# One-pass F32 phase products replaced by three F32R products on high and low halves

## The edit

The biased keys and queries are no longer kept whole. ScalarE writes their high half (F32R, bank plus bias) and VectorE the low half (bank plus bias minus the high half), which frees the bank. The projection matrix is split into two halves too, once at the start. The phases are then the sum in PSUM of three F32R products, high by high, low by high and high by low, in place of one F32 product. Some small tiles that shared a buffer get buffers of their own.

```diff
--- before.py
+++ after.py
@@ -167,7 +167,7 @@
     order_of = lambda *kinds: Order([s for s in steps if s[0] in kinds], left, tail, first, [s for s in tail if s[0] in kinds and s[0] == "wf"])
     order = order_of(*GEMM)
     out_order = order_of("out")
-    hi_order = order_of("out")
+    hi_order = order_of("k", "q", "out")
     gemm_of = lambda w: ("k" if w < KPAIRS else "q", (w % KPAIRS) // GROUPS, w % GROUPS)
 
     ctx = ExitStack()
...
@@ -179,21 +179,22 @@
 
         whi = {"k": kept.win_hi, "v": kept.wf_hi, "q": sb("wq_hi", [P, KD, D], F32R), "o": sb("wo_hi", [P, KD, D], F32R)}
         wlo = {"k": kept.win_lo, "v": kept.wf_lo, "q": sb("wq_lo", [P, KD, D], F32R), "o": sb("wo_lo", [P, KD, D], F32R)}
-        proj_whole = sb("proj_whole", [P, MAP])
-        columns = sb("columns", [P, 3, KD])
-        bias = {"k": columns[:, 0, :], "q": columns[:, 1, :]}
+        proj_hi = sb("proj_hi", [P, MAP], F32R)
+        proj_lo = sb("proj_lo", [P, MAP], F32R)
+        bias = {"k": sb("bk_col", [P, GROUPS]), "q": sb("bq_col", [P, GROUPS])}
         bv_all = sb("bv_all", [P, D])
         bo_all = sb("bo_all", [P, D])
         ident, ends = kept.ident, kept.ends
         half_power = sb("half_power", [P, 2, TPC])
         eps = sb("eps", [P, 2, TPC])
-        singles = sb("singles", [P, 8])
-        zero, ones_row = singles[:, 0:1], singles[0:PATCHES, 1:2]
+        zero = sb("zero", [P, 1])
+        ones_row = sb("ones_row", [PATCHES, 1])
 
 
         xt_hi = [sb(f"xt_hi{c}", [P, KD, CHUNK], F32R) for c in range(CHUNKS)]
         xt_lo = [sb(f"xt_lo{c}", [P, KD, CHUNK], F32R) for c in range(CHUNKS)]
-        whole = [sb(f"whole{r}", [P, CHUNK]) for r in range(2)]
+        stack_hi = [sb(f"stack_hi{r}", [P, CHUNK], F32R) for r in range(2)]
+        stack_lo = [sb(f"stack_lo{r}", [P, CHUNK], F32R) for r in range(2)]
         v = [sb(f"v{c}", [P, TPC, D]) for c in range(CHUNKS)]
         feat = [*kept.feat, *(sb(f"feat{r}", [P, 2, UNIT]) for r in (2, 3))]
         kv_rows = kept.kv_rows
...
@@ -230,16 +231,18 @@
         in_rows = lambda a: a[:].rearrange("p a b -> p (a b)").rearrange("p (k o) -> p k o", k=KD)
         stage = {"v": in_rows(feat[3]), "k": in_rows(feat[1]), "q": in_rows(feat[2]), "o": res[:, :, 0:D]}
         scratch = sb("scratch", [P, 2, D])
+        pstage = scratch[:, 0, 0:MAP]
         w_in = {m: sem(f"w{m}_in") for m in "vkqo"}
         bias_in, const_in, zeroed, proj_in, scaled = sem("bias_in"), sem("const_in"), sem("zeroed"), sem("proj_in"), sem("scaled")
         w_hi_done = {m: sem(f"w{m}_hi_done") for m in "vkqo"}
         x_part_in, k_part_in = [sem(f"x_part_in{n}") for n in range(KD)], [sem(f"k_part_in{n}") for n in range(KD)]
         x_part_hi, x_part_lo = sem("x_part_hi"), sem("x_part_lo")
         w_split = {m: sem(f"w{m}_split") for m in "vkqo"}
+        proj_hi_done, proj_split = sem("proj_hi_done"), sem("proj_split")
 
         wf_grid, wround, wq, win_stage, x_last = kept.xt_raw, scratch[:, 0, :], scratch[:, 1, :], v[0], v[1]
-        g_res_col = columns[:, 2, :]
-        all_ones = scratch[0:PATCHES, 1, 0:PATCHES]
+        g_res_col = sb("g_res_col", [P, KD])
+        all_ones = sb("all_ones", [PATCHES, PATCHES])
         repeats = sb("repeats", [PATCHES, BATCH])
         spread = scratch[0:PATCHES, 0, :].rearrange("p (b q) -> p b q", b=BATCH)
         equal = scratch[0:PATCHES, 1, :].rearrange("p (b q) -> p b q", b=BATCH)
...
@@ -496,18 +499,20 @@
                     last = pe.matmul(out, left_lo(n), right_hi(n), start=False, stop=(n == KD - 1))
                 return last
 
-            def key_phases(of):
+            def key_phases(hi, lo):
                 for t in range(TPC):
                     tok = slice(t * P, t * P + P)
+                    for n, (st, pr) in enumerate(((hi, proj_hi), (lo, proj_hi), (hi, proj_lo))):
+                        for h in range(HPG):
+                            rows = slice(DH * h, DH * h + DH)
+                            last = pe.matmul(phases[:, h, tok], st[rows, tok], pr[rows, :], start=(n == 0), stop=(n == 2))
+                return last
+
+            def query_phases(hi, lo):
+                for n, (st, pr) in enumerate(((hi, proj_hi), (lo, proj_hi), (hi, proj_lo))):
                     for h in range(HPG):
                         rows = slice(DH * h, DH * h + DH)
-                        last = pe.matmul(phases[:, h, tok], of[rows, tok], proj_whole[rows, :], start=True, stop=True)
-                return last
-
-            def query_phases(of):
-                for h in range(HPG):
-                    rows = slice(DH * h, DH * h + DH)
-                    last = pe.matmul(phases[:, h, :], proj_whole[rows, :], of[rows, :], start=True, stop=True)
+                        last = pe.matmul(phases[:, h, :], pr[rows, :], st[rows, :], start=(n == 0), stop=(n == 2))
                 return last
 
             def batch(i, mode):
...
@@ -524,7 +529,7 @@
                         if s in (("v", 0, 0), ("q", 0, 0)):
                             pe.wait_ge(w_split[kind], KD)
                         if s == ("phase", 0):
-                            pe.wait_ge(scaled, 1)
+                            pe.wait_ge(proj_split, 1)
                         if s == ("kvt", 0):
                             pe.wait_ge(const_in, CONSTS)
                             pe.wait_ge(w_split["o"], KD)
...
@@ -547,8 +552,8 @@
                         w = s[1]
                         freed(order.of(mode, gemm_of(w), s))
                         wait(pe, frac_ready, 2 * (PAIRS_A * own + w))
-                        last = (key_phases if w < KPAIRS else query_phases)(whole[w % 2])
-                        last.then_inc(phase_ready, 1)
+                        fill = key_phases if w < KPAIRS else query_phases
+                        fill(stack_hi[w % 2], stack_lo[w % 2]).then_inc(phase_ready, 1)
                     elif kind == "kv":
                         w = s[1]
                         c, g = w // GROUPS, w % GROUPS
...
@@ -661,6 +666,13 @@
                             f = feat[2 * (w % 2) + p]
                             act.wait_ge(fold_ready, 2 * (PAIRS_A * own + w) + p + 1)
                             act.activation(f[:, 0, :], f[:, 0, :], ACT.Sin, scale=-TWO_PI, bias=HALF_PI).then_inc(feat_ready, 1)
+                    elif kind in ("k", "q"):
+                        _, c, g = s
+                        b = bank[order.ring(mode, s, 2)]
+                        w = (0 if kind == "k" else KPAIRS) + c * GROUPS + g
+                        act.wait_ge(product_done, order.at(i, mode, s) + 1)
+                        wait(act, phase_ready, PAIRS_A * batch_of(i, s) + w - 1)
+                        act.activation(stack_hi[w % 2][:], b[:], ACT.Identity, bias=bias[kind][:, g:g + 1]).then_inc(hi_ready, 1)
                     elif kind == "out":
                         w = s[1]
 
...
@@ -759,11 +771,9 @@
                     elif kind in ("k", "q"):
                         _, c, g = s
                         w = (0 if kind == "k" else KPAIRS) + c * GROUPS + g
-                        dve.wait_ge(product_done, n + 1)
-                        wait(dve, phase_ready, PAIRS_A * own + w - 1)
-                        if mode == "first" and w == 0:
-                            dve.wait_ge(bias_in, BIASES)
-                        dve.tensor_scalar(whole[w % 2][:], b[:], bias[kind][:, g:g + 1], None, ALU.add).then_inc(bank_free, 1)
+                        dve.wait_ge(hi_ready, hi_order.at(i, mode, s) + 1)
+                        dve.scalar_tensor_tensor(stack_lo[w % 2][:], b[:], bias[kind][:, g:g + 1], stack_hi[w % 2][:].bitcast(F32),
+                                                 ALU.add, ALU.subtract).then_inc(bank_free, 1)
                     elif kind == "v":
                         _, c, t = s
                         dve.wait_ge(product_done, n + 1)
...
@@ -849,11 +859,15 @@
             dve.memset(half_power[:, 1, :], 0.5)
             dve.memset(eps[:, 0, :], LN_EPS)
             dve.memset(eps[:, 1, :], RMS_EPS)
-            dve.memset(zero, 0.0)
-            dve.memset(ones_row, 1.0).then_inc(zeroed, 1)
+            dve.memset(zero[:], 0.0)
+            dve.memset(ones_row[:], 1.0).then_inc(zeroed, 1)
             low_parts("k")
             dve.wait_ge(proj_in, 16 * HPG)
-            dve.tensor_scalar(proj_whole[:], proj_whole[:], TURNS, None, ALU.mult).then_inc(scaled, 1)
+            dve.tensor_scalar(pstage, pstage, TURNS, None, ALU.mult).then_inc(scaled, 1)
+            dve.wait_ge(scaled, 1)
+            dve.tensor_copy(proj_hi[:], pstage).then_inc(proj_hi_done, 1)
+            dve.wait_ge(proj_hi_done, 1)
+            dve.tensor_tensor(proj_lo[:], pstage, proj_hi[:].bitcast(F32), ALU.subtract).then_inc(proj_split, 1)
             dve.wait_ge(const_in, CONSTS)
             dve.tensor_copy(lens_f[:], lens_i[:]).then_inc(lens_ready, 1)
             dve.wait_ge(bias_in, BIASES)

...
```

(18 more changed lines are left out.)

## The computation

```python
def _fourier_kernel(x, proj_mat):
    p = jnp.einsum('blhd,dm->blhm', x, proj_mat) / math.sqrt(D_HEAD)
    return jnp.concatenate([jnp.cos(p), jnp.sin(p)], axis=-1) / math.sqrt(D_KMAP)
q = (x @ Wq.T + bq).reshape(Bv, Lv, N_HEAD, D_HEAD)
k = (x @ Wk.T + bk).reshape(Bv, Lv, N_HEAD, D_HEAD)
v = (x @ Wv.T + bv).reshape(Bv, Lv, N_HEAD, D_HEAD)
q_prime = _fourier_kernel(q, proj_mat)
k_prime = _fourier_kernel(k, proj_mat)
kv = jnp.einsum('blhm,blhd->bhmd', k_prime, v)
out = jnp.einsum('blhm,bhmd->blhd', q_prime, kv)
out = out.reshape(Bv, Lv, D_MODEL)
return out @ Wo.T + bo
# then: x = layernorm(x + attention); x = layernorm(x + context part); x = layernorm(x + fp6 linear)
```

## The kernel as it stood

| | |
|---|---|
| time, median of 3 (lowest to highest) | 1665.57 us (1665.48 to 1666.74) |
| profiled execution: time, span | 1666.74 us, 1665.0 us |
| TensorE busy | 1596.8 us (96%) |
| TensorE weight loads | 1109.1 us (67%) |
| VectorE busy | 1188.7 us (71%) |
| ScalarE busy | 1082.9 us (65%) |
| GpSimd busy | 708.3 us (43%) |
| mean granted TensorE clock | 0.984 |

### One profiled run, no edit

One profiled execution on the slowest core, in us unless ns is written; L12 is line 12 of the kernel. 1 busy time (PEld: TensorE's weight loads), 2 busy tenths in 40 slices (PEclk: granted clock), 3 DMA queues, 4 the chain that ended last, 5 costly groups with the idle time before them and its releaser, 6 DMA issues. The chain is left out here.

```text
span 1665.0 us, 29081 instructions
## 1 busy us (share of the span) xinstructions
PE 1596.8 (96%) x10932; PEld 1109.1 (67%) x10932; DVE 1188.7 (71%) x1829; ACT 1082.9 (65%) x1390; POOL 708.3 (43%) x668
## 2 busy tenths in 40 slices
PE   5999999999999999999999999988699999999995
PEld 4755765675676667567656656754478887788884
DVE  5687667658757766776776686788577777777774
ACT  4596677667667766866767776667146655665654
POOL 2033106203411520440341053346268878897886
PEclk8999999999999999999999999999899999999998
DMA  5100202200210220120022022001612222222211
GB/s 169 52 26 1 77 1 77 76 2 26 74 54 1 77 77 1 58 79 18 1 76 77 2 77 76 27 26 51 162 33 82 77 83 82 82 81 77 76 45 57
DMA packets 49170, 95.66 MB, mean 57 GB/s; under 512 B 3552, under 2 KB 3872, under 8 KB 49056
## 3 DMA queue, kind: packets, MB, share of 16 engines
q1 hardware_dynamic: 38944, 76.29, 14.5%
q10 hardware_dynamic: 10112, 17.69, 2.9%
HBM read 60.38 MB, written 33.59 MB: 56 GB/s over the span
## 5 line engine op out<-in xcount | busy, mean ns | idle before, releaser
L750 DVE SCALAR_TENSOR_TENSOR feat<-feat,phases 128x1024 f32<-128x1024 f32 x256 | 300.9, 1217 | 182.0 <-ACT feat L650 181.8
L650 ACT ACTIVATE feat<-phases 128x1024 f32<-128x1024 f32 x256 | 248.4, 1023 | 166.7 <-PE phases L504 130.3
L657 ACT ACTIVATE feat<-feat 128x1024 f32<-128x1024 f32 x256 | 271.8, 1062 | 66.7 <-DVE feat L750 57.8
L377 POOL TENSOR_TENSOR xt_hi<-xt_raw,singles 128x512 fp32r<-128x512 f32 x60 | 69.8, 1192 | 526.2 <-PE bank L496 496.9
L663 ACT ACTIVATE feat<-feat 128x1024 f32<-128x1024 f32 x256 | 256.4, 1044 | 9.7 <-DVE feat L757 8.7
L757 DVE TENSOR_SCALAR feat<-feat 128x1024 int32<-128x1024 int32 x256 | 198.7, 778 | 46.8 <-ACT feat L657 46.3
L390 POOL TENSOR_TENSOR res<-res,bo_all 128x512 f32<-128x512 f32 x60 | 71.1, 1210 | 182.8 <-DMA res<-x 182.2
L591 PE MATMUL kv_sum<-feat,kv_cols 128*32 128x512 f32 x1024 | 124.1, 602 | 0.0
L565 PE MATMUL kv_sum<-feat,v 128*32 128x256 f32 x2048 | 123.8, 382 | 0.0
L494 PE MATMUL bank<-xt_hi,win_hi 128*128 128x512 f32 x256 | 109.1, 426 | 8.8 <-DVE win_lo L699 8.8
L1208 ACT ACTIVATE xs<-xs,shift,rstd 128x512 f32<-128x512 f32 x96 | 71.4, 806 | 67.5 <-POOL shift L1083 67.5
(11 more groups left out here) (196 smaller groups left out, 3602.6 us busy)
## 6 DMA issues: line engine op xcount, KB each, us to landing
normed<-res SPq DMA_DIRECT2D x32, 513.0 KB, 4.3
xt_raw<-xT SPq DMA_DIRECT2D x15, 1024.0 KB, 6.8
res<-x SPq DMA_DIRECT2D x30, 512.0 KB, 4.1
xs<-normed SPq DMA_DIRECT2D x24, 513.0 KB, 3.9
out<-xs ACTq DMA_DIRECT2D x24, 512.0 KB, 2.8
feat<-normed SPq DMA_DIRECT2D x8, 513.0 KB, 3.8
out<-feat ACTq DMA_DIRECT2D x8, 512.0 KB, 2.8
xt_raw<-ctx SPq DMA_DIRECT2D x8, 256.0 KB, 3.5
```

The costliest lines, as they stand in the source:

```text
L650: act.activation(feat[2 * (w % 2) + p][:, 0, :], phases[:, 2 * p:2 * p + 2, :].rearrange("p h n -> p (h n)"), ACT.Identity, bias=ROUND).th ...
L657: act.activation(f[:, 1, :], f[:, 0, :], ACT.Sin, scale=-TWO_PI).then_inc(sin_done, 1)
L750: dve.scalar_tensor_tensor(f[:, 0, :], f[:, 0, :], ROUND, phases[:, 2 * p:2 * p + 2, :].rearrange("p h n -> p (h n)"), ALU.subtract, ALU.s ...
```

## Expected

TensorE was taken as the attention stage's bound. 1665.6 + 109 (keys) - 13 (queries) + 3 (bank) = 1765 us in the dear case, shaded to 1750 us; 1683 us in the cheap one; range 1670 to 1790 us.

## Timing with the edit

Change in run time: +0.77%.

| | before | after |
|---|---|---|
| median time | 1665.57 us | 1678.5 us |
| lowest to highest (5 executions each) | 1663.17 to 1666.74 us | 1674.39 to 1681.06 us |
| span of the profiled execution | 1665.0 us | 1675.7 us |
| ScalarE busy | 1082.9 us | 1150.9 us |
| VectorE busy | 1188.7 us | 1186.5 us |

The ratio is 1.0077, with a 95% interval of 1.0062 to 1.0092: slower by 13 us (0.8%), where 84 us were forecast.

What follows compares the result with a forecast made beforehand.

Steps and rivals of the forecast that it cites:

- what its queue gains lengthens the program almost one for one: Attention stage: TensorE, busy 299.11 of 300 us, is the bound, so time added to its queue lengthens the program about equally.
- The queries' gain: Query phases, 64 units: three F32R rounds take 0.7 us where the present products stream for about 0.9 us, 13 us given back.
- The key term: Key phases, 64 units of 1.10 us: 48 weight loads replace 32, adding 27 us or 109 us by the F32R pace.
- The second: Key phases: F32R no faster than F32 at 128 columns, 2.8 us a unit, +109 us; held somewhat likelier.
- the cheap case: Key phases: 16 more records at the old 26 ns spacing, 1.5 us a unit, +27 us; kernel at 1683 us.
- The later release of the bank: Attention stage: the bank comes free a little later, where TensorE waited 5.6 us in all; 3 us more.
- ScalarE's activation: Attention stage: ScalarE gains 128 activations of 0.60 us between sine and cosine, being busy only 210.69 us of 300.

## Looking back

### Why the prediction was wrong in size and right in direction

The main cause: the kernel became 13 us slower because TensorE, the bound of the attention stage, goes through twelve rounds of four heads for a unit of keys where it went through eight (each F32 product counts as two, one for each of its records), at 0.11 us a round in both kernels. The unit's slot grew from 1.10 to 1.49 us, 64 x 0.39 = 25 us. With the keys alone changed the kernel took 1690.37 us against 1666.32 us, +24 us. The later release of PSUM's banks added about 4 us. More than half of the sum was given back: the queries' slots became 11 us shorter, and a move of tiles in SBUF that came with the change made other products faster by about 8 us.

1. That TensorE bounds the stage, and that what its queue gains lengthens the program almost one for one, held: it is busy 299.11 of 300 us before and 298.13 after. It held in full for time added (25 us of slots gave 24 us), and only in part for time taken away (next point).

2. The queries' gain was put at 13 us: three F32R rounds of 0.23 us in place of one F32 product. The slot fell from 1.07 to 0.90 us, 11 us over 64 units. With the queries alone changed the kernel gained only 2.8 us, as TensorE's waits grew by 9 us in that kernel, mostly for the bank and for the low half that frees it.

3. The key term is the step that failed. Two cases were given: the records go on at the old spacing of 26 ns (1.5 us a unit, +27 us), or F32R streams 128 columns no faster than F32, 0.21 us for a round of four heads (2.8 us a unit, +109 us). The second was held likelier and carried the sum. Measured were 0.11 us a round, 1.49 us a unit and 25 us. The 0.21 us of the kernel before are two rounds, as an F32 product has two records, and its trace could not tell columns from rounds: eight records at 26 ns are 0.21 us, and by the queries' pace (512 columns in about 0.9 us) 128 columns of F32 are 0.22 us. For F32R the two part, and the trace held a pointer that was not followed: wide F32R products follow each other every 0.23 us for 512 columns, so that 128 of them at that rate are 0.06 us, half of the 0.11 us that a round takes. With each key product cut in two halves of 64 columns, the same columns in twice the records, a unit took 2.80 us and the kernel 1763.28 us. Had the columns set the pace, the unit would have stayed near 1.5 us. So the cheap case gave the right size, but its even spacing of 26 ns, like the 19 ns read from the query's eight loads, is an average: four weight loads start within 0.02 us, and the next four 0.11 us after the first four, before the change and after it. The page "TensorE: Matmul & The Clock Gate" of the Trainium skill, section "Wait — 56ns, not 53.3ns?", has a floor of about 25 ns from the start of one product to the start of the next, however narrow the product. The average of 28 ns a record lies near it, but in this trace each product of a round starts at most 8 ns after the one before it (median 3 ns), so the floor does not hold between row groups and does not explain the round. Whether the weight loads or a fixed cost of a round set the 0.11 us stays open.

4. The later release of the bank was put at 3 us. Making the halves while keeping the products of before cost 3.9 us (1670.2 against 1666.32 us), and TensorE's waits grew from 12.7 to 17.3 us in the kernel after. That term was nearly right (3 to 6 us by the interval); ScalarE's activation took 0.67 us and not 0.60, and had the room: it is busy 226.12 us of 300.

5. One term was missing: the move of the tiles. The change regroups small tiles in SBUF, and the token tiles thereby start at a multiple of 64 bytes, where before they started 32 bytes past one. The kernel before with an unused tile of 32 bytes ahead of them took 1656.93 us against 1663.65 us (ratio 0.995, interval 0.9934 to 0.9967), and the kernel after with the same tile lost the gain, at 1688.39 us. Against the kernel before, that one has a ratio of 1.0145 (1.0128 to 1.0162), where the change as it was made has 1.0077: without the move the loss is about 24 us and not 13.

The sum with the measured terms: +25 (keys) - 11 (queries) + 4.6 (waits) - 8 (start address) = +10.6 us, against +10.7 us between the two profiled spans and +12.9 us between the medians. That it meets the spans to 0.1 us is luck. In the profiled executions TensorE ended its last product of the first stage at 1182.7 us before and at 1191.3 us after, 8.6 us later, and the rest of the program, which the change does not touch, took 482.3 and 484.4 us at a mean granted clock of 0.97 and 0.96. The executions of one kernel differ in the same way: of the kernel after, one at a mean clock of 0.986 took 1674.39 us and one at 0.982 took 1681.06 us. A few us between medians and single spans are within that spread. For the kernel after with its tiles shifted back, whose waits are 18.7 us, the sum is +25 - 11 + 6 = +20 us, and its profiled span of 1685.4 us is 20.4 us over that of the kernel before, its median 24.7 us.

### What to carry to other kernels

Count the rounds as well as the columns. Where products run side by side in four row groups, each with weights of its own, a round took 0.11 us at 64 and at 128 moving columns alike, and 0.23 us at 512. So splitting an operand into halves paid in TensorE's slot with wide moving operands (512 columns: 0.90 us for three F32R products against 1.07 us for one F32) and lost with 128 columns (1.49 against 1.10 us). A shorter slot is not yet a shorter kernel: of the 11 us that the query slots gave, the kernel with the queries alone changed kept 2.8 us. And before a small difference is put down to an algorithm, compare the pace of products that the change does not touch: when it moved, look at the start addresses, and add a spacer tile to both kernels to take the effect out.

### What was not expected of the hardware

- The start addresses of SBUF tiles change the pace of F32R products. Twelve products of 128x128 by 128x512 for the values took 2.89 us with the token tiles, and the tiles behind them, 32 bytes past a multiple of 64, and 2.81 us at a multiple of 64; the whole kernel changed by 0.5% for 32 bytes. It showed both ways, in two pairs of kernels. Which operand matters was not separated. The clear gains are where a moved tile is the stationary operand: 0.08 us for the values, 0.02 to 0.04 us for the output projection. Where the token tiles are the moving operand the gain was 0.01 to 0.03 us for keys, and for queries at most 0.01 us.
- F32R products with 32 rows run side by side in the four row groups, as F32 ones do: twelve of 512 columns take 0.90 us, and a single round of four 0.23 us, no more than one product of 128 rows and 512 columns. On such packing the page "TensorE: Matmul & The Clock Gate" of the Trainium skill, section "Measured speedup vs the span model", gives 3.07 times for four row tiles of 512 columns; no run here times the same four products one after the other.
